# Layer 0's steps reordered, and the norms between two attention layers split between VectorE and GpSimd

### What is the reference?

```python
def _L0_gnn_ref(x, adj_matrix, Wq, ...):
    scores = jnp.clip(einsum('bhnd,bhjcd->bhnjc', q, kc) / sqrt(Dh), -10.0, 10.0)
    scores = jnp.where(mask == 0, -10.0, scores)
    ctx = einsum('bhnjc,bhjcd->bhnd', softmax(scores), vc)     # summed over the chunks j
    out = ctx @ Wo.T + bo + x
    return layernorm(out) * gamma + beta
def _L1_gnn_ref(x, adj, wq, ...):
    scores = jnp.where(adj == 0, -inf, einsum('bhnd,bhmd->bhnm', q, k) / sqrt(HD))
    return (softmax(scores) @ v) @ wo.T + bo
x = _layernorm(x + _L0_gnn_ref(x, adj, ...))
x = _layernorm(x + _L1_gnn_ref(x, adj, ...))
```

### Which lines change?

- Layer 0: in six of the 16 steps the scores of the next step went ahead of the sums; now every step has next scores, last mix, own sums.
- GpSimd folds the chunk halves of the tiles 6 and 7 ahead of their output projection, and does the first norm's scale and shift and the second norm of the tiles 4 and 5, which VectorE did.
- The residual of the tiles 6 and 7 enters as a matmul with the identity, and their first stats and centring read PSUM; the separate additions are gone.
- Layer 1's first queries come in parts (tile 0, tiles 1 to 3) and are taken by ScalarE, no longer by VectorE. Keys of tiles 4 to 6 are projected ahead of those of tile 7. The second half of the first scores has PSUM banks of its own, 4 to 7.
- The first bias mask is made in layer 0's step 12, and the values of tiles 0 to 3 are projected and taken after the first masks of layer 1.

```diff
     [("K0.first", 6, "act"), ("Q0.0", 7, "dve"), ("K0.rest", 4, "act"), ("V0.0", 6, "act"), ("K0.1", 7, "act"),
      ("V0.1", 6, "act"), ("Q0.1", 6, "dve"), ("BO", 6, "dve")]
-    + [("O0.0", 6, "dve"), ("O0.1", 6, "dve"), ("T1.0", 6, "act"), ("O0.2", 3, "dve"), ("K1.0", 1, "act"), ("O0.3", 7, "dve"),
-       ("Q1.0", 2, "dve")]
-    + [("T1.1", 6, "act"), ("V1.0", 5, "dve"), ("T1.2", 6, "act"), ("T1.3", 7, "act"), ("K1.1", 4, "act"), ("V1.1", 7, "dve")]
+    + [("O0.0", 6, "dve"), ("O0.1", 4, "dve"), ("T1.0", 6, "act"), ("O0.2", 0, "dve"), ("O0.3", 3, "dve"), ("K1.0", 1, "act"),
+       ("Q1.0", 2, "act")]
+    + [("T1.1", 6, "act"), ("T1.2", 7, "act"), ("K1.1", 4, "act"), ("Q1.1", 6, "act"), ("T1.3", 7, "act"), ("K1.2", 5, "act"),
+       ("V1.0", 7, "dve"), ("V1.1", 7, "dve")]
 )
 FILL_AT = {name: n for n, (name, _, _) in enumerate(FILLS)}
 
-SPANS = {"K1.0": (0, 4), "K1.1": (4, 8), "Q1.0": (0, 4), "V1.0": (0, 4), "V1.1": (4, 8)}
-
-SCORES_FIRST = (1, 2, 6, 8, 11, 15)
+SPANS = {"K1.0": (0, 4), "K1.1": (4, 7), "K1.2": (7, 8), "Q1.0": (0, 1), "Q1.1": (1, 4), "V1.0": (0, 4), "V1.1": (4, 8)}
...
 
         def sum_bank(s):
-            return 4 if s == STEPS - 1 else 6
+            return 7 if s == STEPS - 1 else 6
 
         def mix_bank(s):
-            return {STEPS - 2: 5, STEPS - 1: 0}.get(s, 7)
...
@@ -383,29 +384,32 @@
                 name = f"O0.{part}"
                 bank_free(name)
                 t0, t1 = tiles(part)
-                w = (t1 - t0) * P
                 for t in range(t1 - t0):
-                    terms = []
-                    if part == 3:
-                        terms = [scaled[:, s % SCALED, k * P:(k + 1) * P] for s in (STEPS - 2, STEPS - 1) for k in range(4)]
-                    elif part == 2:
-                        terms = [context[2][:, k * P:(k + 1) * P] for k in range(4)]
+                    if part == 0:
+                        pe.wait_ge(l0_added, added_by(FIRST[1] - 1))
                     else:
-                        terms = [context[part][:, t * P:(t + 1) * P]]
-                    for i, term in enumerate(terms):
-                        if t == 0 and i == 0:
-                            if part == 0:
-                                pe.wait_ge(l0_added, added_by(FIRST[1] - 1))
-                            elif part == 1:
-                                pe.wait_ge(l0_folded, 1)
-                            elif part == 2:
-                                pe.wait_ge(l0_added, added_by(FIRST[3] - 1))
-                            else:
-                                pe.wait_ge(l0_scaled, STEPS - 1)
-                        if part == 3 and i == 4:
-                            pe.wait_ge(l0_scaled, STEPS)
-                        mm = pe.matmul(bank_of(name)[:, t * P:(t + 1) * P], term, w_t["O0"],
-                                       start=(i == 0), stop=(i == len(terms) - 1))
+                        pe.wait_ge(l0_folded, 1)
+                        pe.wait_ge(l0_clipped, 2 * STEPS - 2)
+                    mm = pe.matmul(bank_of(name)[:, t * P:(t + 1) * P], context[part][:, t * P:(t + 1) * P], w_t["O0"],
+                                   start=True, stop=True)
+                mm.then_inc(filled, 1)
+
+            def project_last_out0(part):
+
+                target = bank_of(f"O0.{part}")[:, 0:P]
+                pe.wait_ge(l0_clipped, 2 * STEPS)
+                pe.wait_ge(inputs_biased, 4)
+                pe.matmul(target, ident[:, :], x_bo[:, BLOCKS[part][0], :], start=True, stop=False)
+                if part == 2:
+                    pe.wait_ge(l0_folded, 3)
+                    mm = pe.matmul(target, context[2][:, 0:P], w_t["O0"], start=False, stop=True)
+                else:
+                    pe.wait_ge(l0_folded, 5)
+                    pe.matmul(target, scaled[:, (STEPS - 2) % SCALED, 0:P], w_t["O0"], start=False, stop=False)
+                    pe.wait_ge(l0_scaled, STEPS)
+                    for k in range(4):
+                        mm = pe.matmul(target, scaled[:, (STEPS - 1) % SCALED, k * P:(k + 1) * P], w_t["O0"],
+                                       start=False, stop=(k == 3))
                 mm.then_inc(filled, 1)
 
...
 
             def half_scores():
-                pe.wait_ge(l0_clipped, 2 * STEPS)
-                taken_from("K1.0")
                 taken_from("Q1.0")
-                taken_from("O0.2")
-                pe.wait_ge(l0_scaled, STEPS)
+                taken_from("O0.3")
                 for h in range(HEADS):
                     rows = slice(HD * h, HD * (h + 1))
                     mm = pe.matmul(bank(h), q1[0][rows, 0:P], k1[rows, 0:HALF], start=True, stop=True)
                 mm.then_inc(half_scored, 1)
 
             def other_half_scores():
-                pe.wait_ge(half_masked, HEADS)
-                taken_from("K1.1")
+                taken_from("K1.2")
                 pe.wait_ge(q1_moved[0], 2 * DMA)
                 for r in range(HEADS):
                     rows = slice(HD * r, HD * (r + 1))
-                    mm = pe.matmul(bank(r), q1[1][rows, 0:P], k1[rows, HALF:N], start=True, stop=True)
+                    mm = pe.matmul(bank(4 + r), q1[1][rows, 0:P], k1[rows, HALF:N], start=True, stop=True)
                 mm.then_inc(half_scored, 1)
 
             def score1(p):
                 qt, hp = p // 2, p % 2
-                pe.wait_ge(l1_masked, 2 * p)
+                if p == 2:
+                    pe.wait_ge(half_masked, HEADS)
+                    pe.wait_ge(q1_moved[1], 2 * DMA)
+                else:
+                    pe.wait_ge(l1_masked, 2 * p)
                 if p == 8:
-                    pe.wait_ge(copied["act"], copied_by("Q1"))
-                    pe.wait_ge(q1_moved[1], 2 * DMA)
+                    pe.wait_ge(q1_moved[2], 2 * DMA)
...
             fill("K0.rest")
             project_keys0("K0.rest", (1, 4))
             score0(0)
-            for s in range(STEPS + 1):
-                if s and s not in SCORES_FIRST:
-                    sums(s - 1)
+            for s in range(STEPS):
                 if s + 1 < STEPS:
                     score0(s + 1)
...
@@ -588,8 +593,6 @@
                 if s == 1:
                     fill("K0.1")
                     project_keys0("K0.1", (4, 8))
-                if s in SCORES_FIRST:
...
+                if s:
+                    mix0(s - 1)
+                sums(s)
                 if s == 14:
-                    pe.wait_ge(l0_logged, s)
                     fill("O0.1")
                     project_out0(1)
-                if s:
-                    mix0(s - 1)
-                if s == 15:
-                    pe.wait_ge(l0_logged, s)
-                    fill("T1.0")
-                    turn_x1(0)
+            pe.wait_ge(l0_logged, STEPS - 1)
+            fill("T1.0")
+            turn_x1(0)
+            mix0(STEPS - 1)
             fill("O0.2")
-            pe.wait_ge(l0_clipped, 2 * STEPS)
-            project_out0(2)
+            project_last_out0(2)
+            fill("O0.3")
+            project_last_out0(3)
             pe.wait_ge(c_loaded, DMA)
             taken_from("T1.0")
             fill("K1.0")
             project1("K1.0")
-            fill("O0.3")
-            project_out0(3)
             fill("Q1.0")
             project1("Q1.0")
-            half_scores()
             fill("T1.1")
             turn_x1(1)
-            fill("V1.0")
-            project1("V1.0")
+            pe.wait_ge(l0_logged, STEPS)
             fill("T1.2")
             turn_x1(2)
+            half_scores()
+            taken_from("T1.2")
+            pe.wait_ge(l0_scaled, STEPS)
+            fill("K1.1")
+            project1("K1.1")
+            fill("Q1.1")
+            project1("Q1.1")
             fill("T1.3")
             turn_x1(3)
             taken_from("T1.3")
-            fill("K1.1")
-            project1("K1.1")
+            fill("K1.2")
+            project1("K1.2")
             other_half_scores()
+            score1(2)
+            turn(0)
+            fill("V1.0")
+            project1("V1.0")
+            turn(1)
             fill("V1.1")
...
                 take_moments(2 * part)
 
+            def last_stats(part):
+                dve.wait_ge(filled, filled_by(f"O0.{part}"))
+                take_stats(2 * part, bank_of(f"O0.{part}")[:, 0:P])
+                take_moments(2 * part)
+
+            def off_mean(part):
+                n, t = 2 * part, BLOCKS[part][0]
+                dve.wait_ge(moments_made, moments_by(n))
+                dve.scalar_tensor_tensor(out=y[:, t, :], in0=bank_of(f"O0.{part}")[:, 0:P], scalar=moments[:, n, 0, 0:1],
+                                         in1=row_of(GAMMA), op0=ALU.subtract, op1=ALU.mult).then_inc(taken["dve"], 1)
+
             def affine(part):
-                n, (t0, t1) = 2 * part, tiles(part)
-                before = sum(tiles(q)[1] - tiles(q)[0] for q in range(1, part))
-                dve.wait_ge(moments_made, moments_by(n))
```

(179 more changed lines are left out.)

45 lines of the change are left out of this document (19 added, 26 removed).

### What did one profiled run look like?

How to read it: one execution, slowest core, us unless ns; L and a number is a source line. 1 busy time by engine, 2 the same in 40 slices (tenths; PEclk the granted TensorE clock), 3 DMA queues, 4 the chain that set the end, 5 groups by cost and what they waited for, 6 DMA issues and landing times. The chain is left out here.

```text
span 165.8 us, 4186 instructions; the slowest of 8 cores (161.7 to 165.8 us)
## 1 busy us (share of the span) xinstructions
PE 145.9 (88%) x1664; PEld 83.3 (50%) x1664; DVE 131.7 (79%) x256; ACT 117.0 (71%) x206; POOL 41.8 (25%) x50
## 2 busy tenths in 40 slices
PE   7769988998989879898659998999999999999890
PEld 2242213213236246565326665676776776776760
DVE  1377388797979999967876799888989798979643
ACT  3225796959698697984224787988969986998522
POOL 7600011568263599250030000100002100210020
PEclk9975899999999999999985899999999999999998
DMA  4999990099920000000200000030000100010002
GB/s 133 246 142 133 240 167 3 1 147 135 188 42 4 0 4 0 4 4 0 63 0 2 0 0 4 0 67 0 0 6 2 36 0 6 0 36 0 0 5 62
DMA packets 8163, 7.80 MB, mean 47 GB/s; under 512 B 2384, under 2 KB 6224, under 8 KB 8144
## 3 DMA queue, kind: packets, MB, share of 16 engines
q0 software_dynamic: 4976, 3.93, 18.1%
q1 hardware_dynamic: 3168, 3.61, 7.9%
HBM read 10.42 MB, written 0.52 MB: 66 GB/s over the span
## 5 line engine op out<-in xcount | busy, mean ns | idle before, releaser
L720 DVE SCALAR_TENSOR_TENSOR stage<-psum,clip_mask 128x1024 f32<-128x1024 f32 x32 | 37.8, 1213 | 5.0 <-PE psum L429 5.0
L1003 ACT ACTIVATE stage<-stage,row_max 128x1024 f32<-128x1024 f32 x32 | 36.5, 1148 | 5.1 <-DVE row_max L797 3.0
L807 DVE CUSTOM_DVE_ANT_0 stage<-psum,bias_mask 128x1024 f32<-128x1024 f32 x28 | 33.2, 1221 | 6.0 <-issue 4.4
L972 ACT ACTIVATE ring<-stage 128x1024 f32<-128x1024 f32 x32 | 33.5, 1051 | 5.3 <-DVE stage L720 4.9
L520 PEld LDWEIGHTS psum<-ident,stage 128*128 128x128 f32 x256 | 28.1, 143 | 13.2 <-ACT stage L1003 7.5
L520 PE MATMUL psum<-ident,stage 128*128 128x128 f32 x256 | 33.4, 283 | 0.8 <-DVE ring L819 0.6
L1013 ACT ACTIVATE ring<-psum 128x512 f32<-128x512 f32 x34 | 18.3, 595 | 9.5 <-PE psum L520 9.5
L1119 POOL TENSOR_TENSOR context_sum<-context_sum,scaled 128x512 f32<-128x512 f32 x11 | 14.1, 1281 | 36.3 <-DVE scaled L729 36.2
L429 PE MATMUL psum<-q,k 32*128 32x128 f32 (+2 forms) x256 | 19.3, 417 | 3.0 <-DVE stage L720 2.7
L819 DVE COPY ring<-psum 128x512 f32<-128x512 f32 x30 | 19.6, 684 | 1.8 <-PE psum L520 1.8
L443 PE MATMUL psum<-ring,ones 128*32 128x512 f32 x128 | 17.1, 605 | 3.0 <-ACT ring L972 3.0
(11 more groups left out here) (98 smaller groups left out, 155.3 us busy)
## 6 DMA issues: line engine op xcount, KB each, us to landing
bias_mask<-adj POOLq DMA_DIRECT2D x1, 2048.0 KB, 17.7
clip_mask<-adj_t POOLq DMA_DIRECT2D x5, 256.0 KB, 12.8
c_in<-pack_c SPq DMA_DIRECT2D x1, 640.0 KB, 8.5
adj_int<-adj_t SPq DMA_DIRECT2D x1, 512.0 KB, 6.4
clip_mask<-adj_t POOLq DMA_DIRECT2D x1, 512.0 KB, 14.5
x_tok<-x SPq DMA_DIRECT2D x1, 512.0 KB, 11.8
q_moved<-q SPq DMA_DIRECT2D x4, 128.0 KB, 2.3
b_in<-pack_b SPq DMA_DIRECT2D x1, 448.0 KB, 7.3
```

The lines of the kernel that those rows point to most:

```text
L720: dve.scalar_tensor_tensor(out=stage[:, u % STAGE, :].rearrange("p (h n) -> p h n", h=2), in0=pair_banks(u), scalar=0.5, in1=mask_of(s)[:, ...
L807: dve.tensor_tensor_reduce(out=stage[:, u % STAGE, :], in0=psum[:, 2 * (u % 2):2 * (u % 2) + 2, :].rearrange("p b n -> p (b n)"), in1=bias ...
L972: act.activation(ring[:, u % (2 * RING), :], stage[:, u % STAGE, :], ACT.Exp, scale=EXP_SCALE0).then_inc(l0_exped, 1)
L1003: act.activation(stage[:, u % STAGE, :], stage[:, u % STAGE, :], ACT.Exp, bias=row_max[:, u:u + 1], scale=-1.0, accum_out=row_sum[:, u:u + ...
```

### What were the times without the change?

| | before |
|---|---|
| median of 3 runs | 166.95 us (165.88 to 167.9) |
| profiled execution | 167.71 us; span of its slowest core, core 1, 165.8 us |
| spans of cores 0 to 7 | 161.8, 165.8, 162.0, 162.1, 163.8, 163.5, 162.7, 161.7 us |
| their mean granted TensorE clock | 0.997, 0.954, 0.989, 0.995, 0.972, 0.971, 0.985, 0.996 |
| busy on core 1: PE, DVE, ACT, POOL | 145.9, 131.7, 117.0, 41.8 us |

### What was expected?

VectorE late in layer 0, TensorE in mid layer 1 and a chain of short operations between them set the end; -3.5 + 1 + 0.5, and -1, made about -3 us, 163.8 us, range 160.5 to 167.5.

### What happened to the run time?

Change in run time: +2.2%.

| | before | after |
|---|---|---|
| median | 166.51 us (165.88 to 167.9) | 171.56 us (169.53 to 172.82) |
| ratio | | 1.0225, interval 1.012 to 1.033: about 3.8 us slower; the interval lies above 1 and reaches below 1.02 |
| spans of cores 0 to 7 (us) | 161.8, 165.8, 162.0, 162.1, 163.8, 163.5, 162.7, 161.7 | 165.3, 164.1, 164.7, 165.7, 164.8, 167.7, 164.5, 164.3 |
| their granted clock | 0.997, 0.954, 0.989, 0.995, 0.972, 0.971, 0.985, 0.996 | 0.978, 0.972, 0.974, 0.964, 0.975, 0.933, 0.973, 0.973 |

The difference of the two medians, 5.0 us, is larger than the ratio says, since the ratio leaves disturbed runs out.

A forecast was written before the change was run, and what follows sets the result against it.

The forecast's parts named there:

- First step that failed: Transition, last scale to last normalise: operations leave VectorE's chain, so the last normalise comes about 2.5 us earlier.
- Second step that failed: Transition, last normalise to second half of the scores: one late key tile and freer banks gain 1 us at most.
- the stretch from the last scale to the second half of the scores: Transition between the layers, both steps together: -3 to -4 us.
- The way against that was named: GpSimd's folds and norms slow, VectorE waits before tile 7's stats, clock drops later and longer: about 169 us; slower: 0.14.
- Layer 0 was said to gain nothing: Layer 0: only six steps change, VectorE stays the limit, the first bias mask moves in: 0 to +0.7 us.
- The price of the moved values: Values of tiles 0 to 3, 1.06 us of TensorE, move from an idle stretch to where TensorE is full: +1 us.
- such a drop on some core still: New transition: TensorE thinly used, clock still drops on some core, perhaps costing less; -1 us for that or an earlier last scale.

The follow-up runs named there:

- filler run: Changed kernel plus 12 unneeded bf16 matmuls of 512 columns between layer 1's first query projection and the transposes of tiles 4 and 5: 166.51 us, ratio 0.9995.

### Why was the prediction wrong?

It forecast about 3 us less; the kernel became about 3.8 us slower (ratio 1.0225).

**Main cause of the loss.** Between the layers the changed kernel leaves TensorE almost nothing to do: 0.4 to 1.2 us of the 4 us from 76 to 80 us, against 2.3 to 2.5 us before. On all eight cores the granted clock then falls to its lower level, 1.2 of 2.4 GHz (0.50 to 0.75 as a mean from 80 to 84 us), exactly where the chain goes through TensorE. With 12 useless bf16 matmuls put into that gap, and nothing else changed, the clock stayed at 1.00 there on all cores and the ratio to the kernel before went from 1.0225 to 0.9995: the whole loss of 3.8 us, with an uncertainty of about 2 us. The page "TensorE: Matmul & The Clock Gate" of the Trainium skill describes a like case in its section "HAM oscillation — how this bites in real kernels": a wait between bursts lets the clock fall, and the next burst starts cold. The trace agrees, with 2.93 us against 1.56 us for one batch of projections.

That explains the loss, not the missing gain. With the clock held up the kernel was level with the one before, and not 3 us faster. Two steps of the forecast failed apart from the clock.

**First step that failed: from the last scale of layer 0 to the last normalise, tile 7's.** The prediction took VectorE's operations out of this stretch, among them the norms of the tiles 4 and 5, and put it at 2.5 us less. On the slowest core it was 8.31 and became 5.97 us, but that core's last scale was late. On the other seven it became 6.8 to 7.5 us, and 7.5 us on every core with the old form of GpSimd's first norm put back: 0.8 us less. The cost put at nothing was GpSimd's. Tile 7's normalise stands on VectorE behind the second stats of the tiles 4 and 5, and these wait for GpSimd's first norm of the two tiles, which takes 3.2 us and begins only after GpSimd's folds. In each of the five profiled runs with this norm on GpSimd, on each of the eight cores, the last normalise starts 2.65 to 2.67 us after that norm ends.

**Second step that failed: from the last normalise to the second half of the scores** (keys 512 to 1023 of layer 1's first query tile). The prediction said that this would shrink, by 1 us at most, since one tile of keys is projected late and the scores have PSUM banks of their own. It grew from 3.10 to 8.22 us on the slowest core of each kernel, and to 6.8 to 7.9 us on the others. Tile 7 was normed at 80.4 us, but its transpose stands on TensorE behind the first half of the scores and the keys and queries of the other tiles, which took 5.0 us at half the clock, and these stand behind the transposes of the tiles 4 and 5, for which TensorE waited on GpSimd. I had costed the order of VectorE and had not walked TensorE's. The filler run tells the two parts apart: at full clock the stretch is 5.3 us, so the order alone costs 2.2 us and the clock 1.5 to 2.9 us on top. Putting the first half of the scores back in front of those transposes gave 2.3 us.

Together the stretch from the last scale to the second half of the scores was forecast 3 to 4 us shorter than its 11.4 us. At full clock, in the filler run, it was 12.2 to 12.8 us on seven of eight cores, 0.8 to 1.4 us longer.

**The way against that was named came near.** The prediction's strongest way against was that GpSimd is slow, that VectorE waits for it, and that the drop of the clock lasts longer, with about 169 us. It gave it no price in the sum. In the transition the waits are there, short on VectorE (0.35 to 0.43 us) and long on TensorE (2.8 to 3.3 us), and the drop came from 80 us on all cores, which is earlier than before, and not later.

**GpSimd's first norm of the tiles 0 to 3 stalls layer 0 as well.** It takes 6.2 us behind the deviation, where the old form did half of its work ahead of it and took 2.7 us behind it with two operations (55.06 to 57.8 us on one core with the old form put back). VectorE, in order, waited 2.37 us for it late in layer 0, and TensorE's clock fell there too on seven cores. With the old form back the wait and this drop were gone, and the kernel measured 1.9 us faster than the changed one, still 1.0113 of before; that saving is within the noise of the comparison. Both parts undone together gave 3.5 us.

**Layer 0 was said to gain nothing (0 to +0.7 us), and that came out by luck.** The first stats, those of the tiles 0 to 3, came 1.7 to 2.6 us earlier on the six cores that had kept the clock at the start of layer 0 before. I had compared TensorE's order only. The source is ScalarE's: the copies of the first projections stand behind the step's second exponential and no longer in front of it. In the kernel before, TensorE's step order alone left the first stats at 52.4 to 53.5 us, and with ScalarE's order added they came at 50.2 to 51.5 us on seven of eight cores. The wait for GpSimd then ate this lead, 2.4 us. TensorE's step order alone made the kernel before 2.2 us faster all the same (ratio 0.9870). Its profile shows no drop at the start of layer 0, where the kernel before had one on two cores, but it comes back on one core in two other runs with that order, so why the time fell is not shown.

**The price of the moved values was too high.** For the values of the tiles 0 to 3, moved into layer 1, the prediction gave back 1 us. From the first row mask to the end it was 76.5 us before on the four cores that kept the clock, and 76.6 to 76.8 us after on the six that had it back by then: 0.1 to 0.3 us.

**The clock was forecast the wrong way round.** The prediction expected "such a drop on some core still", which "may cost a little less". It came on all eight cores instead of four. On most cores before, what kept TensorE going from 76 to 80 us were the first half of the scores, the transposes of the tiles 4 and 5 and the values of the tiles 0 to 3 (1.14, 0.44 and 1.06 us); the first two now stand behind a wait for GpSimd, and the third in layer 1. The metric is the slowest core's, so more cores at risk alone raise it: of one kernel with the stall and the late half of the scores both undone, a core that kept the clock ended at 160.2 us, and one that did not at 164.8 us.

**What stays open.** With the stall in layer 0 and the late half of the scores undone the clock still fell on six of eight cores, and the kernel was level with the one before. The norms of the tiles 4 and 5 were not given back to VectorE in a run, so what this would give is not measured. Nor was the kernel before run with the filler, though four of its cores have a drop too.

### What carries over to other kernels?

Where a stretch of short, dependent work on the other engines separates two full ones of TensorE, look first at what TensorE still does in it: matmuls that could be moved out of the way may be what keeps its clock up, and a move should be priced at half the clock behind it. Walk the queue of every engine through the changed stretch, since an operation that is ready early gains nothing behind one that waits. And before work goes to GpSimd, ask when its input comes and who stands in line for its output, and take its time for the form in question from a trace. Read a stretch on all cores, since on the slowest alone its start can be what moved.

### What did the runs show of the hardware?

- GpSimd's tensor_scalar with two column operands takes about 0.80 us for one 128x128 tile (3.12 us for four, 3.46 us in one place), where VectorE's takes 0.35 us; its tensor_tensor over 128x512, four times the elements, takes 1.04 to 1.29 us (1.61 us for one of them in the run with the old norm put back). So mean and deviation by tiles cost 3.12 to 3.46 us, and over the whole block, as two operations of 1.04 us, 2.08 us. The page "GPSIMD Engine Reference" of the Trainium skill, section 4.1 "Engine selection", calls one-input operations "roughly line-rate" on GpSimd; for this small form the trace has 2.3 times VectorE's time, and the measurement decides.
- Twelve bf16 matmuls of 512 columns, 2.75 us, in a gap of 3 us kept the clock at 1.00 in the 4 us behind it on all eight cores, though they computed nothing that is used. The transposes behind them began at 79.77 us, against 79.88 us without them.
- The granted clock can differ between the eight cores of one run of one program: with 0.996 as the mean of its span one core ended at 160.2 us, with 0.954 another at 164.8 us. Of these 4.6 us, 0.6 us were there at the first stats.
